# Two normalised layers of a convolutional net: the taps of the last kernel row in one product, the ninth tap summed by GpSimd, the mean added by ScalarE

## The edit

- Outside the early blocks, the products of taps 6, 7 and 8 are one VectorE instruction into three slots of PROD (one slot more than before), instead of two taps into PROD and one into PSUM.
- `final_term` is gone. GpSimd makes eight additions for a block instead of seven, and TensorE's next broadcast waits for the products of the block before, not for `final_term`.
- The mean is added by ScalarE: its pass over X1 for the sums has the mean as bias, and the pass of the sum writes X1 back in place. The pass of the squares now comes first and the sum second.
- In the early blocks TensorE adds taps 0 to 4, ScalarE copies that sum from PSUM into X1 (`early_sum`), and GpSimd adds taps 5 to 8 to it.
- TensorE gets ten extra products on the first image's data around the first group average (`keep_clock`).
- WZ and SEL lose a buffer and an axis; the last scaling of the normalisation's scale and bias is folded into the steps before it.

```diff
-        TENSOR_TAPS = (0, 2, 4, 6)
-        POOL_TAPS = (1, 3, 5, 7)
+        TENSOR_TAPS = (0, 1, 2, 3, 4)
+        POOL_TAPS = (5, 6, 7, 8)
-        ADD_ORDER = (0, 1, 2, 3, 5, 4, 6, 7)
+        ADD_ORDER = (0, 1, 2, 3, 5, 4, 6, 7, 8)
...
             def sum_block_early(g, acc):
-                terms = [PROD[:, k, :, :] for k in POOL_TAPS]
-                if g > 0:
-                    pool.wait_ge(added, g * SUMS)
-                pool.wait_ge(prod_done, g * TAPS + PRODUCED[POOL_TAPS[1]])
-                pool.tensor_tensor(acc, terms[0], terms[1], ALU.add).then_inc(added, 2)
...
+                pool.wait_ge(last_ready, g + 1)
+                for i, k in enumerate(POOL_TAPS):
+                    if g + i > 0:
+                        pool.wait_ge(added, g * SUMS + i)
+                    pool.wait_ge(prod_done, g * TAPS + PRODUCED[k])
+                    pool.tensor_tensor(acc, acc, PROD[:, k, :, :] if k < SUMS else LAST, ALU.add
+                                       ).then_inc(added, 1 if i + 1 < len(POOL_TAPS) else SUMS - i)
...
                     for i, k in enumerate(ADD_ORDER[1:], 1):
                         if i > 1:
-                            pool.wait_ge(added, g * SUMS + i)
-                        if k < SUMS - 1:
-                            pool.wait_ge(prod_done, g * TAPS + PRODUCED[k])
-                        else:
-                            pool.wait_ge(last_ready, g + 1)
+                            pool.wait_ge(added, g * SUMS + i - 1)
+                        pool.wait_ge(prod_done, g * TAPS + (PRODUCED[k] if k < TPT * (WT - 1) else TAPS))
                         pool.tensor_tensor(acc, PROD[:, 0, :, :] if i == 1 else acc, PROD[:, k, :, :], ALU.add
-                                           ).then_inc(added, 2 if i == 1 else 1)
+                                           ).then_inc(added, 1)
...
-                piece_sums(1, pixels(X1[:, parity, :, wide_of(b)]), b, (n * NB + b) * 2)
+                src, mean = pixels(X1[:, parity, :, wide_of(b)]), BACK[:, parity, 1:2]
...
+                act.activation(rows4(JUNK[1][:, :].rearrange("p (a b) -> p a b", a=2)), src, ACT.Square, bias=mean, scale=1.0,
+                               accum_out=PART[:, 1, 1, b:b + 1]).then_inc(sums_ready[1], 1)
+                act.activation(src, src, ACT.Identity, bias=mean, scale=1.0, accum_out=PART[:, 1, 0, b:b + 1]
+                               ).then_inc(sums_ready[1], 1)
...
+            def early_sum(g, parity, j):
+                if (g, j) == (NB, 0):
+                    act.wait_ge(abs_summed, 1)
+                act.wait_ge(tensor_added, (g + 1) * len(TENSOR_TAPS))
+                act.activation(X1[:, parity, :, wide_of(j)], EARLY_SUM, ACT.Identity).then_inc(last_ready, 1)
...
                 elif later(g - 1):
-                    dve.wait_ge(added, (g - 1) * SUMS + TPT * row + len(taps))
+                    dve.wait_ge(added, (g - 1) * SUMS + TPT * row + TPT - 1)
...
                 else:
-                    dve.tensor_tensor(PROD[:, 6:8, :, :], weights(6, 2), shifted(j, 6, 2), ALU.mult).then_inc(prod_done, 2)
-            def last_product(g, j):
-                if not early(g):
-                    dve.wait_ge(prod_done, g * TAPS + SUMS)
-                elif g > 0:
-                    dve.wait_ge(added, g * SUMS)
-                dve.tensor_tensor(LAST if early(g) else LAST_TAP, weights(8)[:, 0, :, :], XN[:, :, tap_of(j, 8)], ALU.mult
-                                  ).then_inc(prod_done, 1)
-            def final_term(g, parity, dst, part):
-                dve.wait_ge(prod_done, (g + 1) * TAPS)
-                dve.scalar_tensor_tensor(out=dst, in0=part, scalar=BACK[:, parity, 1:2], in1=dst, op0=ALU.add, op1=ALU.add
-                                         ).then_inc(last_ready, 1)
+                    dve.tensor_tensor(PROD[:, 6:9, :, :], weights(6, 3), shifted(j, 6, 3), ALU.mult).then_inc(prod_done, 3)
...
-                elif isinstance(g, int) and 0 < g <= EARLY:
+                elif later(g):
                     pe.wait_ge(prod_done, g * TAPS)
-                elif later(g):
-                    pe.wait_ge(last_ready, g)
...
+            def keep_clock(count):
+                for _ in range(count):
+                    pe.matmul(PS[:, BCAST, 0:BLK], X[:, 0, 0, 0:P], X[:, 0, 0, 0:BLK], start=True, stop=True)
+            pe.wait_ge(first_loaded[0], 16)
+            keep_clock(6)
             pe.wait_ge(consts_loaded, 16 * CONSTS)
             group_average(0, 0)
+            keep_clock(4)
...
-                        add_products(g, 0, 2)
+                        add_products(g, 0, 1)
...
-                        add_products(g, 4, 6)
+                        add_products(g, 2, 3, 4)
```

More of the change, by code:

```diff
@@ L107, in program @@
         HL = sb("HL", [P, 2, KT, FLAT], F16)
-        PROD = sb("PROD", [P, TAPS - 1, KT, WIDE])
+        PROD = sb("PROD", [P, TAPS, KT, WIDE])
         T = sb("T", [P, 2, WIDE], F16)
         WH = sb("WH", [TPT * WROWS, 2, WIDE], F16)
-        WZ = sb("WZ", [TPT * WROWS, 2, WT, WIDE], F16)
+        WZ = sb("WZ", [TPT * WROWS, WT, WIDE], F16)
         CW = sb("CW", [P, KT, TAPS, KT * P], F16)
@@ L115, in program @@
         B2 = sb("B2", [TPT * WROWS, 3, WT])
-        SEL = sb("SEL", [TPT * WROWS, TPT, P], F16)
+        SEL = sb("SEL", [TPT * WROWS, P], F16)
         GAVG = sb("GAVG", [P, P])
@@ L123, in program @@
         CSC = sb("CSC", [P, KT])
-        JUNK = [sb("JUNK_X", [P, 2, KT * PIX // PIECES], F16), sb("JUNK_X1", [P, 2, KT * BLK], F16)]
+        JUNK = [sb("JUNK_X", [P, 2, KT * PIX // PIECES], F16), sb("JUNK_X1", [P, KT * BLK], F16)]
         PART = sb("PART", [P, 2, 2, PIECES])
@@ L134, in program @@
         TMP = sb("TMP", [P, 2])
-        NORM = sb("NORM", [P, 2, 2, 2])
         NORM_UP = sb("NORM_UP", [P, 2, 2, 2])
@@ L221, in program @@
         EARLY_SUM = PS[:, CONV:CONV + KT, 0:WIDE]
-        LAST_TAP = PS[:, BCAST:BCAST + TPT:TPT - 1, 0:WIDE]
         def cols_of(j):
@@ L348, in _ @@
             for dst, src in ((GAVG[:, :], group_avg), (W1[:, :, :], w1t), (BN[:, :], bn), (W2F[:, :], w2t),
-                             (B2[:, 0, :], b2_rows), (SEL[:, :, :], tap_sel), (HSC[:, :], half_scale), (MASK[:, :], low_mask),
+                             (B2[:, 0, :], b2_rows), (SEL[:, :], tap_sel), (HSC[:, :], half_scale), (MASK[:, :], low_mask),
                              (IDENT, identity)):
@@ L392, in sum_block_early @@
             def sum_block_early(g, acc):
-                terms = [PROD[:, k, :, :] for k in POOL_TAPS]
-                if g > 0:
-                    pool.wait_ge(added, g * SUMS)
-                pool.wait_ge(prod_done, g * TAPS + PRODUCED[POOL_TAPS[1]])
-                pool.tensor_tensor(acc, terms[0], terms[1], ALU.add).then_inc(added, 2)
-                for i in range(2, len(terms)):
-                    pool.wait_ge(added, g * SUMS + i)
-                    pool.wait_ge(prod_done, g * TAPS + PRODUCED[POOL_TAPS[i]])
-                    pool.tensor_tensor(acc, acc, terms[i], ALU.add).then_inc(added, 1)
-                pool.wait_ge(added, g * SUMS + len(terms))
-                pool.wait_ge(last_ready, g + 1)
-                pool.tensor_tensor(acc, acc, LAST, ALU.add).then_inc(added, SUMS - len(terms))
+                pool.wait_ge(last_ready, g + 1)
+                for i, k in enumerate(POOL_TAPS):
[4 more added lines that the diff above has]
+                                       ).then_inc(added, 1 if i + 1 < len(POOL_TAPS) else SUMS - i)
             def sum_abs(i):
@@ L466, in piece_sums @@
                 for h, func in enumerate((ACT.Identity, ACT.Square)):
-                    junk = JUNK[kind][:, h, :].rearrange("p (a b) -> p a b", a=2)
-                    junk = rows4(junk) if kind else junk
+                    junk = JUNK[0][:, h, :].rearrange("p (a b) -> p a b", a=2)
                     if later(before + h - 1):
@@ L498, in x1_piece @@
                     act.wait_ge(chain[1], (n - 1) * STEPS + 1)
-                piece_sums(1, pixels(X1[:, parity, :, wide_of(b)]), b, (n * NB + b) * 2)
+                src, mean = pixels(X1[:, parity, :, wide_of(b)]), BACK[:, parity, 1:2]
+                if later(n * NB + b):
+                    act.wait_ge(sums_ready[1], (n * NB + b) * 2)
+                act.activation(rows4(JUNK[1][:, :].rearrange("p (a b) -> p a b", a=2)), src, ACT.Square, bias=mean, scale=1.0,
+                               accum_out=PART[:, 1, 1, b:b + 1]).then_inc(sums_ready[1], 1)
+                act.activation(src, src, ACT.Identity, bias=mean, scale=1.0, accum_out=PART[:, 1, 0, b:b + 1]
+                               ).then_inc(sums_ready[1], 1)
             def normalise(n, parity, b):
@@ L614, in step @@
                         root(1, im.n - 1)
+                    if im.here and early(im.n * NB + j):
+                        early_sum(im.n * NB + j, im.parity, j)
                     if isinstance(im.n, int) and im.n == 0 and j < SIGN_PARTS:
@@ L673, in scale_and_bias @@
```

(58 more changed lines are left out.)

## The program it belongs to

```python
def _gn(v, G=32, eps=1e-5):
    g = v.reshape(B_, G, C_ // G, H_, W_)
    m = jnp.mean(g, axis=(2, 3, 4), keepdims=True)
    s = jnp.var(g, axis=(2, 3, 4), keepdims=True)
    return ((g - m) / jnp.sqrt(s + eps)).reshape(v.shape)

# layer 0, on v = _gn(x)
t = relu(einsum('bchw,oc->bohw', v, w1) * scale + shift)          # 64 channels
weight = einsum('bchw,oc->bohw', t, w2) + b2                      # 16 groups x 9 taps
patches = the nine shifted copies of v, padded by 1
out = (weight.reshape(B, 16, 1, 9, H, W) * patches).sum(axis=3)   # 16 channels share a weight
x = x + out
# layer 1: bin_w = mean(|w|) * sign(w), 256 x 256 x 3 x 3
x = x + conv3x3(_gn(x), bin_w)
```

## The kernel as it stood

| | before |
|---|---|
| time, median of 3 runs (lowest to highest) | 2093.98 us (2092.93 to 2097.34) |
| the profiled execution's own time | 2093.03 us |
| its span | 2091.2 us |
| TensorE matmul busy | 1979.9 us, 95% |
| VectorE busy | 1847.9 us, 88% |
| GpSimd busy | 1660.4 us, 79% |
| ScalarE busy | 1234.9 us, 59% |
| mean granted TensorE clock | 0.986 of full speed |
| TensorE's share of the chain of waits that ended last | 71% |

### One profiled run, no edit

The page is one execution under the profiler, slowest core; times in us unless marked ns, Lnnn a source line. Parts: engine busy times, 40 slices in busy tenths (PEclk is TensorE's granted clock), DMA queues, the critical chain, the costliest instruction groups (busy, mean ns, idle before and its releaser), DMA issues.

```text
span 2091.2 us, 32905 instructions
## 1 busy us (share of the span) xinstructions
PE 1979.9 (95%) x10732; PEld 958.1 (46%) x10732; DVE 1847.9 (88%) x2140; ACT 1234.9 (59%) x2113; POOL 1660.4 (79%) x789
## 2 busy tenths in 40 slices
PE   4778999999999999999999999999999999999999
PEld 1333444444444444444444444444444444444455
DVE  6788989899998989989889998989989898999866
ACT  5656566575656657565665756657565665755431
POOL 4666888888888888888888887888878888888861
PEclk9889999999999999999999999999999999999999
DMA  4100201102020020202002020110202002000011
GB/s 176 59 3 9 89 27 48 68 27 90 28 89 18 28 90 27 89 27 89 29 27 89 27 90 28 53 63 27 90 27 89 18 28 89 27 27 27 33 39 54
DMA packets 36161, 108.07 MB, mean 52 GB/s; under 512 B 2960, under 2 KB 30704, under 8 KB 31984
## 3 DMA queue, kind: packets, MB, share of 16 engines
q1 hardware_dynamic: 35952, 105.55, 13.1%
HBM read 54.16 MB, written 51.38 MB: 50 GB/s over the span
## 4 chain that ended last, share of the span: by engine, by line
PE 71%; DVE 13%; ACT 7%; issue 6%; POOL 2%; DMA 0%; SPq 0%; ACTq 0%; DVEq 0%; POOLq 0%
PE PS L995 54%; PE PS L961 5%; ACT JUNK_X L471 4%; DVE PROD L714 4%; PE PS L976 4%; PE PS L950 3%; PE PS L1098 3%; POOL X L442 2%; DVE WZ L749 1%; DVE HL L757 1%; PE PS L1020 1%; ACT PS L540 1%; DVE PROD L716 1%; DVE PS L729 1%; DVE PROD L735 1%
## 5 line engine op out<-in xcount | busy, mean ns | idle before, releaser
L995 PE MATMUL PS<-HL,CW 128*128 128x456 f16 (+1 forms) x7560 | 1551.2, 354 | 18.2 <-DVE HL L757 15.0
L442 POOL TENSOR_TENSOR X<-X,PROD 128x912 f32<-128x912 f32 x618 | 1311.6, 2122 | 105.8 <-POOL X L442 49.6
L995 PEld LDWEIGHTS PS<-HL,CW 128*128 128x128 f16 x7560 | 710.1, 97 | 741.1 <-issue 96.0
L529 ACT ACTIVATE WH<-PS,B,MASK 96x456 f16<-96x456 f32 x336 | 243.8, 726 | 342.6 <-PE PS L961 340.6
L471 ACT ACTIVATE JUNK_X<-X 128x784 f16<-128x784 f32 (+1 forms) x464 | 410.9, 888 | 10.5 <-POOL X L442 10.5
L714 DVE TENSOR_TENSOR PROD<-PS,XN 128x2736 f32<-128x2736 f32 x112 | 336.4, 3004 | 46.5 <-PE PS L976 38.1
L442 POOL TENSOR_TENSOR X<-PROD 128x912 f32<-128x912 f32 x103 | 219.2, 2128 | 182.7 <-DVE PROD L714 182.7
L721 DVE TENSOR_TENSOR PROD<-PS,XN 128x1824 f32<-128x1824 f32 x112 | 230.1, 2055 | 76.1 <-PE PS L976 48.4
L518 ACT ACTIVATE T<-PS,BNF 64x228 f16<-64x228 f32 x224 | 120.2, 536 | 285.6 <-PE PS L950 282.7
L749 DVE SCALAR_TENSOR_TENSOR WZ<-PS,B,WH 96x456 f16<-96x456 f32 x336 | 228.4, 680 | 22.5 <-ACT WH L529 22.0
L716 DVE TENSOR_TENSOR PROD<-PS,XN 128x1824 f32<-128x1824 f32 x112 | 229.5, 2049 | 4.6 <-PE PS L976 4.6
(11 more groups left out here) (79 smaller groups left out, 1038.9 us busy)
## 6 DMA issues: line engine op xcount, KB each, us to landing
out_dram<-X SPq DMA_DIRECT2D x111, 448.0 KB, 2.9
X<-x_dram SPq DMA_DIRECT2D x30, 1568.0 KB, 9.9
X<-x_dram SPq DMA_DIRECT2D x4, 784.0 KB, 6.5
X<-conv_w_dram SPq DMA_DIRECT2D x1, 2304.0 KB, 11.6
out_dram<-X SPq DMA_DIRECT2D x2, 224.0 KB, 2.1
X<-w2t_dram SPq DMA_DIRECT2D x1, 144.0 KB, 7.3
SEL<-sel_dram SPq DMA_DIRECT2D x1, 72.0 KB, 6.7
GAVG<-group_avg_dram SPq DMA_DIRECT2D x1, 64.0 KB, 8.1
```

Source lines behind the costliest of these rows:

```text
L442: pool.tensor_tensor(acc, PROD[:, 0, :, :] if i == 1 else acc, PROD[:, k, :, :], ALU.add).then_inc(added, 2 if i == 1 else 1)
L529: act.activation(WH[:, buf, :], PS[0:TPT * WROWS, WTILE, 0:WIDE], ACT.Identity, bias=B2[:, 2, i:i + 1], scale=MASK[:, :]).then_inc(high_re ...
L995: ins = pe.matmul(PS[:, CONV + o, rows], CW[:, t, k, P * o:P * (o + 1)], HL[:, h, t, tap_of(b, k)][:, rows], start=first, stop=last)
```

## Expected

The prediction took GpSimd, with its eighth addition, to become the bound in place of TensorE. 2094 us plus 36 us for 103 blocks, 0 for the other terms, less 2 us hidden at the end, gave about 2128 us (2112 to 2142).

## Timing with the edit

Run time went up by 1.2%.

| | before | after |
|---|---|---|
| median (lowest to highest) | 2093.45 us (2089.92 to 2097.34) | 2121.29 us (2120.62 to 2121.97) |
| ratio, 95% interval | 1 | 1.0123 (1.0108 to 1.0139) |
| span of the profiled execution | 2091.2 us | 2118.8 us |

The ratio is that of the fast runs of both kernels; the two medians alone give 1.0133, which lies within the interval.

A forecast was written before the change was run, and what follows sets the result against it.

The forecast's parts named there:

- GpSimd's eighth addition: In the blocks after the early ones, it makes GpSimd the bound instead of TensorE: 0.35 us more in each of 103 blocks, 36 us.
- the size of GpSimd's block: Additions start 2.26 us apart, each waiting for the one before; eight take about 18.0 us, against TensorE's 17.67 us a block.
- The early blocks: First nine blocks: VectorE's saved 1.17 us each against TensorE's fifth tap and waits on GpSimd; with other terms, 0 ± 6 us.
- what is removed lies off the path: VectorE's 1.17 us addition, merged last-row products and TensorE's waits, a few tenths of a microsecond a block, are not on GpSimd's path.
- the end: After the last blocks, TensorE's leftover convolutions hide a few microseconds of GpSimd's lateness, 2 us in the sum.
- the clock: At the start, extra products should lift the granted clock, 0.81 at 60 to 150 us; counted within 0 ± 6 us.
- The rival: GpSimd's additions without the 0.16 us gap: eight take 17.1 us, TensorE stays the bound, 2070 us; faster was given 8%.

## Afterwards

### Why the direction and the size came out, and which steps missed

**The main cause is GpSimd's eighth addition.** The forecast was that it makes GpSimd, not TensorE, the bound from the tenth block on. That held: GpSimd's wait for the first product of a block fell from 133.2 us to 4.1 us between 600 and 1900 us, and with only the eighth addition left out the changed kernel fell from 1.0123 to 0.9936 of the time before, 39 us, with TensorE at the head of the chain of waits again. The forecast of 2128 us (2112 to 2142) against 2121.29 us measured was close in part by luck: its terms were 36 us for the steady blocks, 0 for the early ones and 2 us saved at the end, and the traces have 9.3, 13.6 and 4.7 us lost. An error of 27 us one way and two of 14 and 7 us the other nearly cancel.

**Missed, the size of GpSimd's block.** The step said that the additions start 2.26 us apart because each waits for the one before it, so that eight take 18.0 us, 0.35 us more than a block of the kernel before, 36 us in 103 blocks. Measured: 17.82 us a block against 17.72 us, and 9.3 us in the 102 blocks up to the last. The step erred twice.

It took GpSimd's wait for the first product, 133.2 us in 73.6 blocks or 1.8 us a block, for all its slack. The groups of the kernel before also show 23.0 us of waiting for the second group of products in the middle of a block, 0.3 us a block. With 2.1 us of slack an eighth addition of 2.2 us costs about 0.1 us a block, 10 us in all (an estimate), close to the 9.3 us measured.

And it gave every addition the same spacing. Every addition but the first waits for the one before it, yet the gap of 0.16 us stands only ahead of those in the loop over images that are the first to wait for a new count of finished products: four of seven before, three of eight after, because taps 6, 7 and 8 now come from one instruction and share one count. Where no gap is shown, the starts lie 2.20 us apart instead of 2.28 us. The first addition of a block does not wait for the last one of the block before: in the changed kernel it starts at 1227.41 us, when the last has started 2.1 us earlier and ends at 1227.46 us. So eight additions take 17.7 us at their own pace, not 18.0 us. Where the images are written out instead of looped, the same additions follow each other without a shown gap, six in 13.12 us, which the trace of the kernel before had already. GpSimd there, in the loop and behind it:

```profile
1739.97 2.14 POOL L442 TENSOR_TENSOR X<-PROD 128x912 f32<-128x912 f32 x1 [0.39 <-DVE PROD L714]
1742.19 2.12 POOL L442 TENSOR_TENSOR X<-X,PROD 128x912 f32<-128x912 f32 x1
1744.48 4.32 POOL L442 TENSOR_TENSOR X<-X,PROD 128x912 f32<-128x912 f32 x2 [0.16 <-POOL X L442]
1748.95 2.12 POOL L442 TENSOR_TENSOR X<-X,PROD 128x912 f32<-128x912 f32 x1 [0.16 <-POOL X L442]
...
1757.12 2.12 POOL L442 TENSOR_TENSOR X<-PROD 128x912 f32<-128x912 f32 x1 [1.48 <-DVE PROD L714]
1759.33 13.12 POOL L442 TENSOR_TENSOR X<-X,PROD 128x912 f32<-128x912 f32 x6
```

Letting the additions of taps 3, 5 and 4 wait for one count took another gap away, and a block to 17.73 us. The mean gap of seven additions was carried over to the eighth without asking what makes a gap.

**Missed, the early blocks.** They were put at 0, give or take 6 us. Put back alone they gave 17 us; changed alone in the kernel before they cost 11 us (ratio 1.0040 to 1.0069). The parts had been named, among them that ScalarE's sums would wait for GpSimd, but not priced. In the nine early blocks GpSimd now begins its four additions only when TensorE's sum of five taps has been copied by ScalarE, at the end of a block instead of in its middle. In the changed kernel, the ninth block's additions and the first of the tenth:

```profile
186.53 6.53 POOL L397 TENSOR_TENSOR X<-X,PROD 128x912 f32<-128x912 f32 x3 [9.96 <-ACT X L559]
193.19 2.12 POOL L397 TENSOR_TENSOR X<-X 128x912 f32<-128x912 f32 x1
195.26 2.14 POOL L432 TENSOR_TENSOR X<-PROD 128x912 f32<-128x912 f32 x1
```

It so began the tenth block 13.6 us late, while VectorE's products began 7.7 us late. Most of those 7.7 us came in one step, from the first image to the second, 22.98 us instead of 15.61 us; there ScalarE stood 5.94 us for GpSimd, and letting two other instructions go first took 3.5 us off the step. An engine without slack carries such a late start to the end: with the early blocks put back, GpSimd began the tenth block 13.7 us sooner and the last one 14.4 us sooner. Where it has slack, in the kernel with only the early blocks changed, it was 15.5 us late in the tenth block and 12.9 us in the eleventh. That the early blocks cost more beside the eighth addition (17 us) than without it (11 us) is likely, but the difference is hardly more than its uncertainty.

**Right, but not used: what is removed lies off the path.** The forecast was that VectorE's saved work brings nothing, and in the changed kernel it brought nothing. TensorE's waits for VectorE's last addition were put at a few tenths of a microsecond a block; the trace of the kernel before has 9.6 us of them from 600 to 1900 us, 0.13 us a block. But what was removed is worth something: with seven additions the changed steady part is 25 us faster than the old one with the same early blocks, a block 17.54 us. The eighth addition's 39 us eat these 25 us and 14 us more, and the early blocks' 11 us come on top: 39 - 25 + 11 = 25 us, 1.2% of 2094 us (the three are differences of ratios along one row of kernels, so they have to add up). The saved 25 us belong to the whole rest of the change; its parts were not tried one by one.

**Missed, the end.** The end was to hide 2 us of GpSimd's lateness; it added 4.7 us instead, and nothing with seven additions (107.1 us from the last block's first addition to the end, as before). The last block has the eighth addition too (some 2.1 us), and TensorE ran out of convolutions it could do and waited 7.58 us for the statistics of the last sum. In the trace of the changed kernel:

```profile
2026.33 1.04 ACT L492 ACTIVATE JUNK_X<-X,BACK 128x896 f16<-128x896 f32 x1 [16.42 <-POOL X L432]
...
2028.81 0.58 PE L998 MATMUL PS<-TOT,GAVG 128*128 128x2 f32 x2 [7.58 <-DVE TOT L662]
```

**Missed, the clock.** The extra products at the start were to lift the granted clock of 0.81 at 60 to 150 us. It stayed 0.81. Without them the kernel took 2122.44 us, 1 us more; at most they start the first block some 1 us sooner. From 20 to 60 us the clock was lower with them, 0.83, than without them (0.91) and in the kernel before (0.96).

**The rival** (no gaps at all, TensorE stays the bound, 2070 us) was half right on the gaps, but eight additions without them still take 17.49 us (from 1779.78 to 1797.27 us in the changed kernel's written-out images), hardly less than TensorE's block of 17.54 us, taken from the kernel with seven additions. Its 17.1 us left out the 0.08 us between additions that no view shows as a gap.

On the exchange itself: the Trainium skill, page "GPSIMD Engine Reference", section "Engine selection", puts two-input elementwise work on VectorE, as GpSimd is about twice as slow there. The traces agree: the addition that left VectorE took 1.17 us there for 912 elements a partition (it added the mean as well), and takes 2.12 us on GpSimd. By the table in section "Elementwise — side-by-side cycle accounting" of that page, 4497 ns for 2048 elements, an estimate for 912 elements is 2.00 us; the measured 2.12 us decides.

### What to carry to other kernels

Before work is moved to an engine that looks 79% busy, take its pace from one block where it waits for nobody, and compare that with the bounding engine's block: GpSimd's seven additions had 2.1 us of slack, 1.8 us ahead of the first and 0.3 us in the middle, and the eighth needed 2.2 us. A saving on another engine is only paid out up to the next bound, here 25 us that went unseen. Then price the start as well: once an engine bounds the steady part, what delays its first full block is added to the end, nearly microsecond for microsecond (13.7 us at the tenth block were 14.9 us of span).

### What the runs showed of the hardware that was not expected

- In a loop over a register, GpSimd's gap between two dependent additions is 0.16 us where the later one waits for a value not made yet, and below what the timeline shows where the value of the wait on the products is the one just used; with constants no gap is shown at all (17.49 us for eight additions instead of 17.72 us). Between the trace with three such gaps in a block and that with two, a block differed by 0.09 us. A gap too short to be shown is still 0.08 us: six additions in 13.12 us.
- Ten more TensorE products in the first 17 us left the granted clock at 60 to 90 us at 0.77, with them and without them. From 20 to 60 us it was 0.83 with them and 0.91 without.
- In a steady part that is the same code, with TensorE as the bound, the number of short stretches at the lower clock differed: seven in one trace and three in the other between 200 and 1700 us, each worth some 1.7 us, so about 7 us between the two (an estimate).
